# Joining the last layer inside its shared tiles, and moving the loads of latent attention

### Which function is being tuned?

```python
x = x + attention0(layernorm(x)) * silu(ffn0(layernorm(x)))
xn = layernorm(x, axis=-1)
s = _L1_attn_ref(xn, ...)            # 16 heads, latent width 32, causal; then y @ cproj_w.T + cproj_b
# _L1_ffn_ref:
    vals, idx = jax.lax.top_k(probs, TOP_K)                 # 2 of 8 experts for each token
    y = jnp.einsum('tef,efh->teh', act, W2) + b2
    out = jnp.einsum('te,teh->th', cw, y)
    shared = jax.nn.silu(x @ Ws1 + bs1) @ Ws2 + bs2         # one expert that sees every token
    out = out + SHARED_SCALE * shared
g = _silu(_L1_ffn_ref(xn, ...))
x = x + s * g
```

### What was edited?

In the second layer the shared tiles (loop index t) do what `combine` did. For every shared tile SyncE also loads s, and three tiles behind it x and both routed outputs. TensorE transposes s beside the tile's rows and projects it between the tile's two products. VectorE adds the bias to it, adds 0.1 times the shared output to the sum of the routed ones that GpSimd has made, and multiplies three tiles behind; ScalarE applies Silu two tiles behind and stores four behind; GpSimd adds x (`join`, three tiles behind) in front of the sum of the routed outputs of the current tile. `combine`, and the trip of the shared output through memory, are gone. The first loads of the routed outputs wait for all scatters of the routed tiles. In `attend_latent` the two loads of m are issued by SyncE in kb 1 (behind the 12 loads of `place` in kb 0), the three loads of the split input by ScalarE at the end of kb 2 and not of kb 1, and the two 64 KB loads of a tile's rows are one with a broadcast source.

```diff
--- before.py
+++ after.py
@@ -894,7 +894,9 @@
         rows = sb(f"c{l}_rows", [P, N, HALVES, ROW_W])
         tags = sb(f"c{l}_tags", [P, N, HALVES, 2])
         tags_done, biased = S("tags"), S("biased")
-        xT = sb(f"c{l}_xT", [P, 2, SLOTS])
+        last = next_layer is None
+        TURNED = 2 * SLOTS if last else SLOTS
+        xT = sb(f"c{l}_xT", [P, 2, TURNED])
         hT = sb(f"c{l}_hT", [P, 2, FB, SLOTS])
         y = sb(f"c{l}_y", [P, N, HALVES, P])
         ps_x = psum(f"c{l}_ps_x")
@@ -906,6 +908,19 @@
         shared_out = [S(f"shared_out{i}") for i in range(N)]
         turned, xT_done, h_mm, h_done, y_mm, y_done = (
             S("turned"), S("xT"), S("h_mm"), S("h"), S("y_mm"), S("y"))
+        if last:
+            x_old, s_old, first, second, gate, made_s, joined = (
+                sb(f"c{l}_{n}", [P, N, HALVES, P]) for n in ("x", "s", "first", "second", "gate", "made_s", "joined"))
+            ps_s = psum(f"c{l}_ps_s")
+            s_in = [S(f"s_in{i}") for i in range(N)]
+            tile_in = [S(f"tile_in{i}") for i in range(N)]
+            out_out = shared_out
+            added, summed, gated, s_mm, s_biased, product, stored = (
+                S("added"), S("summed"), S("gated"), S("s_mm"), S("s_biased"), S("product"), S("stored"))
+            tiles = lambda ap: ap.rearrange("(t a p) n -> t p a n", a=HALVES, p=P)
+            x_view, s_view, out_view = tiles(L.x_in), tiles(L.s), tiles(L.x_out)
+            first_view, second_view = tiles(L.routed[0:TOKENS, :]), tiles(L.routed[TOKENS:2 * TOKENS, :])
+            LOADS = 3
         if next_layer:
             pads = sb(f"c{l}_pads", [P, 2, ROUTED_ROWS // FILLS // P, ROW_W])
             pads_zero, numbered = S("pads_zero"), S("numbered")
@@ -929,8 +944,9 @@
                         step(tt, i, shared)
                 return body
             turn(False)(0)
-            with eng.Fori(1, ROUTED_TURNS) as tt:
+            with eng.Fori(1, ROUTED_TURNS - 1) as tt:
                 turn(False)(tt)
+            turn(False)(ROUTED_TURNS - 1)
 
             turn(True)(ROUTED_TURNS)
             turn(True)(ROUTED_TURNS + 1)
@@ -938,6 +954,13 @@
                 turn(True)(tt)
             turn(True)(TURNS - 1)
 
+        def shared_turn(tt):
+            return tt - ROUTED_TURNS
+
+        def joins(tt, shared):
+
+            return last and (shared or isinstance(tt, int) and tt >= ROUTED_TURNS)
+
         def weights_of(tt, shared):
 
             return 16 * WEIGHT_DMAS * (ROUTED_TURNS + 1 if shared else tt + 1)
@@ -952,6 +975,19 @@
         with nc.Block() as block:
             @block.sync
             def _(sp):
+                def load_tile(q, i):
+
+                    if isinstance(q, int) and q < 0:
+                        return
+                    if isinstance(q, int) and q == 0 and i == 0:
+                        for j in range(N):
+                            sp.wait_ge(routed_out[j], 32 * ROUTED_TURNS)
+                    k = N * q + i
+                    wait(sp, stored, k - N + 1)
+                    for dst, src in ((x_old, x_view), (first, first_view), (second, second_view)):
+                        sp.dma_start(dst[:, i], src[bass.ds(k, 1)].rearrange("o p a n -> (o p) a n")
+                                     ).then_inc(tile_in[i], 16)
+
                 def step(tt, i, shared):
                     t = N * tt + i
                     expert = E
@@ -959,6 +995,11 @@
                         expert = sp.value_load(w["tile_expert"][0:1, bass.ds(t, 1)], min_val=0, max_val=E)
 
                     first_shared = isinstance(tt, int) and tt == ROUTED_TURNS
+                    if shared and last:
+                        q, k = shared_turn(tt), N * shared_turn(tt) + i
+                        wait(sp, turned, t - N + 1)
+                        sp.dma_start(s_old[:, i], s_view[bass.ds(k, 1)].rearrange("o p a n -> (o p) a n")
+                                     ).then_inc(s_in[i], 16)
                     if shared and l == 0 and not first_shared:
                         wait(sp, y_done, t - N + 1)
                     else:
@@ -969,6 +1010,8 @@
                         src = shared_in[bass.ds(t - ROUTED, 1)]
                         sp.dma_start(rows[:, i, :, 0:P], src.rearrange("o p a n -> (o p) a n")
                                      ).then_inc(rows_in[i], 16)
+                        if last:
+                            load_tile(*follow(shared_turn(tt), i, -3))
                         if not first_shared:
                             return
                     else:
@@ -987,15 +1030,23 @@
                                      ).then_inc(weights_in[i], 16)
 
                 each_tile(sp, step)
+                if last:
+                    for i in range(1, N):
+                        load_tile(SHARED // N - 1, i)
 
             @block.tensor
             def _(pe):
-                def turn(tt, i):
+                def turn(tt, i, shared):
                     t = N * tt + i
                     pe.wait_ge(rows_in[i], 16 * (tt + 1))
                     wait(pe, xT_done, t)
                     for a in range(HALVES):
                         mm = pe.transpose(ps_x[:, a * P:(a + 1) * P], rows[:, i, a, 0:P], w["ident"][:, :])
+                    if joins(tt, shared):
+                        pe.wait_ge(s_in[i], 16 * (shared_turn(tt) + 1))
+                        for a in range(HALVES):
+                            mm = pe.transpose(ps_x[:, SLOTS + a * P:SLOTS + (a + 1) * P], s_old[:, i, a],
+                                              w["ident"][:, :])
                     mm.then_inc(turned, 1)
 
                 def go_up(tt, i, shared):
@@ -1004,7 +1055,8 @@
                     pe.wait_ge(weights_in[i], weights_of(tt, shared))
                     wait(pe, h_done, H_STEPS * (t - 1))
                     for j in range(FB):
-                        mm = pe.matmul(ps_h[s][:, j * SLOTS:(j + 1) * SLOTS], up[:, i, j * P:(j + 1) * P], xT[:, s, :],
+                        mm = pe.matmul(ps_h[s][:, j * SLOTS:(j + 1) * SLOTS], up[:, i, j * P:(j + 1) * P],
+                                       xT[:, s, 0:SLOTS],
                                        start=True, stop=True)
                     mm.then_inc(h_mm, 1)
 
@@ -1019,16 +1071,28 @@
                                            start=(j == 0), stop=(j == FB - 1))
                     mm.then_inc(y_mm, 1)
 
+                def project_s(tt, i):
+
+                    k = N * shared_turn(tt) + i
+                    wait(pe, s_biased, k)
+                    for a in range(HALVES):
+                        at = SLOTS + a * P
+                        mm = pe.matmul(ps_s[:, a * P:(a + 1) * P], xT[:, i % 2, at:at + P], w["cprojT"][:, :],
+                                       start=True, stop=True)
+                    mm.then_inc(s_mm, 1)
+
                 def step(tt, i, shared):
                     nt, ni = follow(tt, i, 1)
                     if inside(N * nt + ni, ETILES):
-                        turn(nt, ni)
+                        turn(nt, ni, shared)
                     go_up(tt, i, shared)
+                    if shared and last:
+                        project_s(tt, i)
                     before = follow(tt, i, -1)
                     if inside(N * before[0] + before[1], ETILES):
                         go_down(*before)
 
-                turn(0, 0)
+                turn(0, 0, False)
                 each_tile(pe, step)
                 go_down(TURNS - 1, N - 1)
 
@@ -1046,6 +1110,30 @@
                 if next_layer:
                     fill_slots(pool, next_layer, pads, pads_out, pads_zero, numbered)
                 loop(pool, ROUTED_TURNS, body)
+
+                def add_routed(q, i):
+
+                    k = N * q + i
+                    pool.wait_ge(tile_in[i], 16 * LOADS * (q + 1))
+                    pool.tensor_tensor(first[:, i], first[:, i], second[:, i], ALU.add).then_inc(added, 1)
+
+                def join(q, i):
+
+                    k = N * q + i
+                    carried(pool, (product, 1), (product, k + 1), (out_out[i], 16 * q))
+                    pool.tensor_tensor(joined[:, i], made_s[:, i], x_old[:, i], ALU.add).then_inc(stored, 1)
+
+                def shared_body(q):
+                    for i in range(N):
+                        before = follow(q, i, -3)
+                        if not (isinstance(q, int) and before[0] < 0):
+                            join(*before)
+                        add_routed(q, i)
+
+                if last:
+                    loop(pool, SHARED // N, shared_body)
+                    for i in range(1, N):
+                        join(SHARED // N - 1, i)
                 for i in range(N):
                     pool.wait_ge(routed_out[i], 32 * ROUTED_TURNS)
 
@@ -1070,14 +1158,44 @@
                             act.activation(hT[:, s, j, :], ps_h[s][:, j * SLOTS:(j + 1) * SLOTS], ACT.Silu,
```

(129 more changed lines are left out.)

### What does the profiler show before the change?

One profiled execution on the slowest core, in us unless ns is written; L12 is line 12 of the kernel. 1 busy time (PEld: TensorE's weight loads), 2 busy tenths in 40 slices (PEclk: granted clock), 3 DMA queues, 4 the chain that ended last, 5 costly groups with the idle time before them and its releaser, 6 DMA issues. The chain is left out here.

```text
span 3061.5 us, 62739 instructions
## 1 busy us (share of the span) xinstructions
PE 2650.9 (87%) x15822; PEld 1815.2 (59%) x15822; DVE 1942.8 (63%) x4723; ACT 1429.7 (47%) x2253; POOL 1192.2 (39%) x1686
## 2 busy tenths in 40 slices
PE   3649999999999959999673899999999998999984
PEld 2425555554555459999662455555555555999974
DVE  2678888888888613322275777777777773333327
ACT  0316666666666612222261355666666564444431
POOL 1031221122112135550011677877777773555100
PEclk9969999999999979999855899999999999999996
DMA  6844344444444266662492777777777774777439
GB/s 223 265 90 72 68 72 71 74 69 68 75 72 72 52 250 211 213 208 90 110 309 77 174 180 176 178 181 177 178 180 183 176 177 131 229 230 225 122 97 278
DMA packets 518972, 465.58 MB, mean 152 GB/s; under 512 B 120336, under 2 KB 378224, under 8 KB 516592
## 3 DMA queue, kind: packets, MB, share of 16 engines
q1 hardware_dynamic: 453584, 370.19, 50.2%
q10 hardware_dynamic: 45312, 38.82, 5.3%
q0 software_dynamic: 20000, 55.68, 5.1%
HBM read 221.14 MB, written 115.41 MB: 110 GB/s over the span
## 5 line engine op out<-in xcount | busy, mean ns | idle before, releaser
L1539 DVE TENSOR_REDUCE d_maxima<-d_ps_m 128x1 f32<-128x512 f32 x1024 | 676.2, 688 | 102.7 <-PE d_ps_m L1612 93.4
L1504 ACT ACTIVATE d_probs<-d_ps_s 128x1024 f32<-128x1024 f32 x512 | 503.7, 1022 | 369.3 <-PE d_ps_s L1593 369.3
L2158 ACT ACTIVATE d_probs<-d_ps_s 128x512 f32<-128x512 f32 (+1 forms) x704 | 370.5, 557 | 313.1 <-PE d_ps_m L2390 155.4
L1612 PE MATMUL d_ps_m<-d_k,d_q 96*128 96x512 f32 x1024 | 397.5, 432 | 19.6 <-DVE d_ps_o L1520 19.1
L1018 PEld LDWEIGHTS c_ps_y<-c_down,c_hT 128*128 128x128 f32 x3328 | 405.6, 192 | 11.0
L1018 PE MATMUL c_ps_y<-c_down,c_hT 128*128 128x128 f32 x3328 | 406.3, 275 | 0.0
L1007 PE MATMUL c_ps_h<-c_xT,c_up 128*128 128x256 f32 x1664 | 400.1, 384 | 0.0
L1472 POOL DMA_INDIRECT slots_in<-d_rows,d_index x128 | 124.0, 969 | 690.7 <-DMA d_rows<-xn 631.7
L1042 POOL DMA_INDIRECT routed<-c_y,c_tags x288 | 277.3, 963 | 289.3 <-DVE c_y L1117 214.5
L2256 DVE CUSTOM_DVE_ANT_0 d_masked<-d_ps_m,mask 128x384 f32<-128x384 f32 (+1 forms) x512 | 302.7, 621 | 131.6 <-PE d_ps_m L2390 129.9
L1612 PEld LDWEIGHTS d_ps_m<-d_k,d_q 96*128 96x128 f32 x1024 | 196.0, 192 | 275.7 <-DVE d_maxima L1539 220.9
(11 more groups left out here) (294 smaller groups left out, 3464.5 us busy)
## 6 DMA issues: line engine op xcount, KB each, us to landing
d_qk<-d_parts SPq DMA_DIRECT2D x768, 128.0 KB
c_down<-in_down SPq DMA_DIRECT2D x152, 256.0 KB
d_x<-d_x_parts ACTq DMA_DIRECT2D x192, 128.0 KB
c_up<-in_up SPq DMA_DIRECT2D x76, 258.0 KB
c_up<-in_up SPq DMA_DIRECT2D x76, 256.0 KB
c_rows<-slots_in SPq DMA_DIRECT2D x144, 132.0 KB, 2.6
d_q<-q SPq DMA_DIRECT2D x128, 128.0 KB
d_rows<-xn SPq DMA_DIRECT2D x256, 64.0 KB, 2.5
```

Of the source, the lines that this page charges most:

```text
L1504: act.activation(probs[:, offset % PROBS, 2 * pair:2 * pair + 2, 0:wide], pair_scores(kb, pair), ACT.Exp, scale=L.scale).then_inc(exps, 1)
L1539: dve.tensor_reduce(maxima[:, h, qb:qb + 1], ps_m[r][:, :], AX.X, ALU.max).then_inc(drained, 1)
L1612: mm = pe.matmul(bank[:, 0:wide], q[g][0:M_ROW, h, qb * P:(qb + 1) * P], k[g][0:M_ROW, h, 0:wide], start=True, stop=True)
L2158: act.activation(probs[kb][:, i * heads:(i + 1) * heads, :], ps_s[r][:, 0:heads * wide].rearrange("p (h n) -> p h n", h=heads), ACT.Exp, s ...
```

### How long did it take before?

| what | us |
|---|---|
| median of 3 runs (range) | 3060.81 (3060.34 to 3061.3) |
| the profiled execution, its time / its span | 3063.33 / 3061.5 |
| busy, of the span: PE / DVE / ACT / POOL | 2650.9 / 1942.8 / 1429.7 / 1192.2 |
| window 1800:1900 (latent attention), PE / DVE / ACT / POOL busy | 92.43 / 76.78 / 58.89 / 79.17 of 100 |
| window 2900:2960 (shared tiles), PE / DVE / ACT / POOL busy | 60.00 / 17.17 / 25.35 / 0.00 of 60 |
| window 2966:3062 (`combine`), DMA share, traffic | 0.99, 265 GB/s |
| window 1700:2100: issues of `d_qk<-d_mT`, two for a unit | 58 (median 602 ns each) |

### Did it help?

Run time went down by 3.1%.

The change takes 2967.1 us, median of 4 runs (2960.97 to 2972.33), against 3061.06 us before: ratio 0.9693, 95% interval 0.9673 to 0.9712, or 94.0 us less. The profiled execution has a span of 2967.1 us, 94.4 less than before.

What follows compares the result with a forecast made beforehand. The prediction took the end to be bound by two stages in a row, TensorE-bound shared tiles and a transfer-bound joining block. Saving 64 us there and 13 us in latent attention gave 3061 - 64 - 13 = 2984 us, range 2958 to 3001.

Steps and rivals of the forecast that it cites:

- the separate joining block: Behind the shared tiles' last product: its 94.6 us all go; 64 us saved after 22.7 and 8 us are paid back.
- What a shared tile pays: Shared tiles, TensorE: two more transposes (0.22 us) and two 128-column products (0.49) make 0.71 us a tile, 22.7 for 32.
- The start and the end of the stage: Shared tiles: the start may lose 2 us on routed outputs; the chain behind the last product takes about 6 us.
- What moving ScalarE's issues gives: Latent attention: five loads issued ahead of kb 2's exponentials cost TensorE 33 us over 64 units; 13 us come back.
- The discount: Latent attention: only about 40% of 33 us returns; the rest turns into waits on VectorE or the later exponential.
- The way it could have turned out slower: Latent attention: m's loads land 1.5 us late in every unit, 96 us lost against 64 saved, 3093 us; slower 0.03.

### Why was the prediction right, and where its sizes were off?

The forecast was 2984 us (2958 to 3001), and the change takes 2967.1 us. The main cause of the measured gain is the one named: the separate joining block is gone. It took 94.6 us behind the last product, in which TensorE was busy 41 us, at 0.63 of its clock, and waited 46.7 us for transfers. Its work now runs beside that of the shared tiles, whose transfers filled 0.22 of the DMA engines' time before and 0.62 after; it costs 27.5 us more there and 7.7 us behind the last product. The joining alone took the time from 3061.3 to 3005.0 us, 56.3 of the 94.0 us. The second cause is ScalarE's issue of transfers in latent attention: those edits alone took it to 3022.4 us, 38.9 us less. The two add up (95.2 us). The forecast had 64 and 13 us for them, so one part was put 8 us too high and the other 26 us too low; that the total missed by 17 us only, and lay inside the range, is in part because these two errors offset each other.

- **What a shared tile pays.** Two more transposes and a small product were put at 0.71 us a tile, from the time that instructions of the same shapes took in the same stage. Measured: a tile took 4.39 us where it took 3.73, so 0.66 us more, 21 us for 32 tiles. Right. That VectorE, ScalarE, GpSimd and SyncE would stay out of the way held: TensorE was busy 40.00 of 40 us from 2900 to 2940, VectorE 19.88.
- **The start and the end of the stage.** 2 us were given for the start and 6 for the chain behind the last product. The chain took 7.7 us. The start took about 6: TensorE waited 3.56 us for rows, the clock fell to its lower level for part of the next tile, and a first product of 1.89 us took 3.62. The joining was forecast at 64 us and gave 56. Of the 8 us between, about 4 are this start and 2 the chain, against 2 us less for the tiles; the rest lies in front of the shared tiles. With the joining alone the stretch between latent attention and the last routed tile took 3.9 us longer, at a lower clock. With the joining's loads issued a tile later the wait for rows vanished and TensorE waited 2.38 us for VectorE, which stood behind the first sum of routed outputs; the time stayed the same (ratio 0.9694 against 0.9693). TensorE: Matmul & The Clock Gate, a page of the Trainium skill, says in its Part 1, section "What's actually happening", that the throttled state is the default and activity lifts it; the trace agrees (0.50 from 2828 to 2832 us, behind the wait of 3.56 us, and 1.00 from 2834 us on, with TensorE busy in between). The wait alone does not decide it: with the rows of latent attention loaded by two transfers again, and all else as in the change, the same place had a wait of 3.60 us at a clock of 1.00 throughout, and the stretch from the last routed tile to the last product took 3.4 us less. So the clock's part, some 3 us, is not a fixed cost.
- **What moving ScalarE's issues gives: the step that was mis-sized.** The mechanism was right: five transfers issued ahead of the exponentials of step kb 2 held them back, and TensorE's q product (`d_ps_s<-d_z_mixed,wqk`) waited for one of them. The prediction read 33 us of such waiting and let 40% come back, 13 us, since the rest would turn into other waits. Measured: 38.9 us by time, and 36.7 us by the trace between the first and last row of maxima (829.8 to 793.1). The 40% were too low, and the share put to other waits too high. The 29.3 us that TensorE lost there in the stage are gone from the trace, and little came in their place: a wait of 3.7 us for the m row, 1.4 us for a masked exponential, and no more for VectorE than before. TensorE's idle time in the stage fell by 24.7 us, from 51.5 to 26.8. The other 12.0 us came out of its busy time; 6.2 us of that are the q product's instructions, whose mean went from 649 to 596 ns, and what the rest is stays open. That part of the same wait was recorded as busy time is a reading that no run here tests. The discount had no row behind it. TensorE was busy 92 to 95 us in 100 and VectorE 79, so behind the released wait there was no engine near its limit but TensorE itself.
- **Why either move is enough.** With only m's two loads taken from ScalarE the kernel took 3028.1 us, 33.3 less (27 to 37), though ScalarE still paused 1.53 us (2.83 before), and latent attention took 791.6 us, within 1 us of all the edits together. If the gain went with the length of the pause, it would have been 14 us. With only the three loads of the split input moved to the next step it took 3030.4 us, 31.0 less (20 to 42), and the wait of the q product was gone too; 23 us, for the length of the pause, lie inside that interval, so this run decides nothing by its time. TensorE loses only what the pause exceeds its own slack: 29.3 us in 57 waits, 0.5 us a time on average and 1.4 at most, and a move that takes out 1.2 us or more leaves nothing of it in the list of waits.
- **The way it could have turned out slower.** The loads of m, queued behind 12 loads of 128 KB, might have landed late in every unit. TensorE waited for m once in the whole stage, for 3.7 us. Half a unit lies between the issue (1898.97 us in one unit) and the score product of the next unit that needs it (1905.56 us), and that was enough. The Trainium skill, DMA: Bandwidth & Descriptors, section "Issuing engines are not separate DMA queues", says that transfers of all issuing engines run on the same 16 DMA engines and that spreading the issue saves only the sequencer's time of issue; the trace agrees: the traffic is about the same, its share rose from 0.75 to 0.81 as the stage became shorter, and what was saved is the 0.6 us that each issue takes from ScalarE's order.
- **The single load for a tile's rows** was given nothing and gave nothing: with two loads again the whole change took 0.9695 of the time before, against 0.9693.

The stretch from the end of latent attention to the last routed tile took 296.9 us before and 301.0 after. The clock goes with it: over the eight kernels profiled it took 296.4 to 296.9 us where the clock was 1.00 in its first 20 us and near 1.00 again after 30, and 299.5 to 302.1 us where it was lower there, with TensorE's waits about the same and its busy time 2.6 to 4.3 us longer. All four kernels that join are among the longer ones, but so is the one with only m's loads moved, which joins nothing (299.9 us). Open is what tips the clock there, the joining or chance, and what the start of the shared tiles would take with the first sum of routed outputs out of VectorE's way.

### What carries over to other kernels?

Work of a block that waits on transfers can move into a stage where one engine is always busy and the transfers are not, even if it adds to that engine: here 0.66 us on each tile of 3.73 us, and 6 and 8 us at the two ends, took the place of a block of 94.6 us. Price it by the time of like instructions in that stage, and add what the first and the last tile pay. An engine that computes and issues transfers pays for each issue in its own order: read the issues that stand ahead of the operation which the busiest engine waits for, and move only as many as exceed that engine's slack. Do not discount a wait that is to be removed unless a row shows the next engine near its limit.

### What did the runs show of the hardware?

An issue on ScalarE or SyncE took 0.6 us of the issuing engine's order in latent attention for the 128 KB transfers (medians 599 and 632 ns before) and also for the 8 KB rows of m (602 ns). Neither size nor load explains this: the 64 KB row loads of the same stage took 398 ns, and in the routed tiles, at a DMA share of 0.78, the loads of 132 KB took 389 ns (median). In the shared tiles 128 KB took mostly 0.37 to 0.47 us (share 0.6). What makes some transfers slower to issue was not tried. Of two profiles with a 3.6 us wait of TensorE at the same place, one showed a clock of 0.50 behind it, from 2828 to 2832 us, and one 1.00. In the kernel whose loads of the split input alone were moved, shorter waits were followed by the lower level too: behind one of 1.96 us the clock was 0.50 from 1803 to 1816 us, though TensorE was then busy, and it fell from 1.00 to 0.50 about 1 us behind one of 1.31 us.
